# Causal attention on head pairs: two row tiles for the first scores, and one output bank used twice

**Trace summary.** One profiled execution on the slowest core, in us unless ns is written; L12 is line 12 of the kernel. 1 busy time (PEld: TensorE's weight loads), 2 busy tenths in 40 slices (PEclk: granted clock), 3 DMA queues, 4 the chain that ended last, 5 costly groups with the idle time before them and its releaser, 6 DMA issues. The chain is left out here.

```text
span 3002.1 us, 43570 instructions
## 1 busy us (share of the span) xinstructions
PE 2507.2 (84%) x13254; PEld 1088.7 (36%) x13254; DVE 2302.9 (77%) x4200; ACT 1892.0 (63%) x3760; POOL 1220.9 (41%) x1394
## 2 busy tenths in 40 slices
PE   6897799999999799969999999996846566665666
PEld 4544222222222354424444444375721111111266
DVE  7777788888888567866666666676459999999963
ACT  2212588888888511216666666604649999999764
POOL 2014534433334201528898888911732121200036
PEclk8999899999999989979999999996979999999879
DMA  3002322222233200552222222264221111111123
GB/s 101 1 1 74 100 75 75 75 75 75 75 103 91 84 1 1 178 190 73 87 88 88 90 89 86 84 210 139 78 79 42 44 41 43 42 43 33 34 73 92
DMA packets 193925, 229.11 MB, mean 76 GB/s; under 512 B 55824, under 2 KB 122128, under 8 KB 193248
## 3 DMA queue, kind: packets, MB, share of 16 engines
q1 hardware_dynamic: 158960, 193.15, 20.1%
q0 software_dynamic: 31360, 30.05, 4.0%
q10 hardware_dynamic: 3376, 3.15, 0.4%
HBM read 139.72 MB, written 87.95 MB: 76 GB/s over the span
## 5 line engine op out<-in xcount | busy, mean ns | idle before, releaser
L1350 DVE TENSOR_REDUCE neg_max<-ps 128x1 f32<-128x1024 f32 x512 | 602.1, 1220 | 98.6 <-PE ps L1243 90.9
L1323 ACT ACTIVATE prob<-ps 128x512 f32<-128x512 f32 x1024 | 556.1, 601 | 94.3 <-PE ps L1257 85.6
L2650 DVE TENSOR_REDUCE neg_max<-ps 128x1 f32<-128x1024 f32 x512 | 581.1, 1214 | 13.8 <-PE ps L2444 13.1
L2520 ACT ACTIVATE ps<-ps,neg_max 128x1024 f32<-128x1024 f32 x512 | 557.4, 1091 | 23.9 <-DVE neg_max L2650 23.1
L1530 POOL TENSOR_TENSOR acc<-acc,prob 128x512 f32<-128x512 f32 (+3 forms) x320 | 534.8, 1691 | 65.3 <-PE ps L1624 31.8
L1779 DVE CUSTOM_DVE_ANT_0 ps<-ps,mask_strip 128x512 f32<-128x512 f32 (+7 forms) x512 | 382.6, 777 | 221.8 <-PE ps L1598 221.8
L2444 PE MATMUL ps<-k_stack,q_stack 128*128 128x512 bf16 x1024 | 335.5, 415 | 234.3 <-ACT ps L2520 213.0
L1738 ACT ACTIVATE prob<-ps 128x512 f32<-128x512 f32 (+3 forms) x640 | 270.5, 473 | 210.1 <-PE ps L1612 149.7
L1257 PE MATMUL ps<-q_stack,k_stack 128*128 128x512 bf16 x1024 | 312.1, 386 | 7.1 <-DMA k_low<-k_parts 5.0
L1267 PE MATMUL ps<-prob,v 128*32 128x512 f32 x2048 | 281.4, 621 | 0.9 <-ACT prob L1323 0.7
L2444 PEld LDWEIGHTS ps<-k_stack,q_stack 128*128 128x128 bf16 x1024 | 62.8, 99 | 501.8 <-ACT ps L2520 423.0
(11 more groups left out here) (368 smaller groups left out, 3925.3 us busy)
## 6 DMA issues: line engine op xcount, KB each, us to landing
q_stack<-q_parts SPq DMA_DIRECT2D x576, 48.0 KB
k_stack<-k_parts SPq DMA_DIRECT2D x576, 48.0 KB
o_quads<-o_out SPq DMA_DIRECT2D x64, 256.0 KB
v<-v_wide SPq DMA_DIRECT2D x32, 512.0 KB
o_pairs<-o_out SPq DMA_DIRECT2D x64, 256.0 KB
num<-o_pairs SPq DMA_DIRECT2D x8, 2048.0 KB, 8.2
q_parts<-parts SPq DMA_DIRECT2D x24, 384.0 KB, 2.8
k_parts<-parts SPq DMA_DIRECT2D x24, 384.0 KB, 2.9
```

The source lines that it names most:

```text
L1323: nc.scalar.activation(prob[:, m % RING, :], ps[:, bank(m), :], ACT.Exp).then_inc(exped.sem, 1)
L1350: nc.vector.tensor_reduce(neg_max[:, i.slot(2), m:m + 1], ps[:, first:first + 2, :].rearrange("p b n -> p (b n)"), AX.X, ALU.max, negate=T ...
L2520: nc.scalar.activation(s, s, ACT.Exp, bias=neg_max[:, n % 2, qt:qt + 1], accum_out=sums[:, cols(n * KTS + qt, 1)]).then_inc(summed.sem, 1)
L2650: nc.vector.tensor_reduce(neg_max[:, n % 2, qt:qt + 1], ps[:, first:first + 2, :], AX.XY, ALU.max, negate=True).then_inc(maxed.sem, 1)
```

**Old kernel.**

| What | Value |
|---|---|
| Time, median of 3 runs | 3003.59 us (3000.12 to 3010.07) |
| Time of the profiled execution | 3004.04 us, span 3002.1 us |
| PE, DVE, ACT, POOL busy in the span | 84%, 77%, 63%, 41% |
| First scores of the stage, L1598 | 768 matmuls, 215.0 us busy, 1298.8 to 1919.9 us |
| Row maxima, L1779 | 512 operations, 382.6 us busy, 221.8 us of idle time before them |
| Exponentials, L1738 | 640 in the largest group of forms, 270.5 us busy |
| Sums on POOL, L1530 | 320 in the largest group of forms, 534.8 us busy |

**Task.**

```python
qc = jnp.einsum('bthd,dl->bthl', q, Wc)
att = jnp.einsum('bthl,bshl->bhts', qc, k) * SCALE
causal = jnp.tril(jnp.ones((Tv, Tv), dtype=bool))
att = jnp.where(causal[None, None], att, -jnp.inf)
att = jax.nn.softmax(att, axis=-1)
y = jnp.einsum('bhts,bshl->bthl', att, v).reshape(Bv, Tv, N_HEAD * LATENT)
```

**Modification.** First scores: the two heads of a pair are computed next to each other, head 0 on contraction rows 0 to 63 and head 1 on rows 64 to 127 of the array, each with 8 of the 9 part products; the second head's stack is laid out from row 64 and wraps round to row 0, with the ninth product and the shift rows there. Each head has two banks of its own, and the eight query tiles are now eight steps for both heads where there were sixteen. Second scores use all 128 rows, as before. Output: one bank instead of two. Units of work (key tile, query half) are ordered by query half; the first half is read out by ACT before the second is begun in the same bank. The list of calls in `step` is written anew to go with this, and so are the places where ACT reads outputs, sums and maxima. The load of a pair has 14 DMAs for the stacks where it had 12.

```diff
@@ -1433,15 +1433,20 @@
 
 
+PAIR_PLACES = (((0, 0, 3, 0), (1, 0, 3, 24), (2, 0, 3, 48)),
+               ((0, 0, 3, 64), (1, 0, 3, 88), (2, 0, 2, 112), (2, 2, 3, 0)))
+PAIR_SHIFT = (72, 8)
+
+
 def load_stack_pair(sp, S, i, q_stack, k_stack, loaded):
 
     b, h = i.times(2) // H, i.times(2) % H
     for n in (0, 1):
-        for r in range(PARTS):
-            rows = slice(r * PARTS * HD, (r + 1) * PARTS * HD)
+        for r, first, end, at in PAIR_PLACES[n]:
+            rows = slice(at, at + (end - first) * HD)
             q = S.q_parts[bass.ds(b, 1), r, bass.ds(h + n, 1), :, :].rearrange("b h d t -> (b h) d t")
-            sp.dma_start(q_stack[rows, n, :], q.broadcast_to([PARTS, HD, SEQ])).then_inc(loaded, 16)
-            k = S.k_parts[bass.ds(b, 1), :, bass.ds(h + n, 1), :, :].rearrange("b a h d t -> (b a) (h d) t")
+            sp.dma_start(q_stack[rows, n, :], q.broadcast_to([end - first, HD, SEQ])).then_inc(loaded, 16)
+            k = S.k_parts[bass.ds(b, 1), first:end, bass.ds(h + n, 1), :, :].rearrange("b a h d t -> (b a) (h d) t")
             sp.dma_start(k_stack[rows, n, :], k).then_inc(loaded, 16)
@@ -1452,18 +1457,19 @@
     CH = SEQ // GROUP
     VD = LATENT
-    SMALL, LARGE, S2, OB = 0, 1, 3, 6
+    S1, S2, OB = (0, 2), 4, 7
+    HALF = 64
     RING2 = 3
-    units = [(kt, c) for kt in range(KTS) for c in range(CH) if kt * P < (c + 1) * GROUP]
+    units = [(kt, c) for c in range(CH) for kt in range(KTS) if kt * P < (c + 1) * GROUP]
     NU = len(units)
-    FIRST = CH
-    ADDS = NU - FIRST
+    added_units = [u for u, (kt, c) in enumerate(units) if kt > 0]
+    ADDS = len(added_units)
     COUPLES = NU // 2
     RING = 5
-    turns = list(range(10)) + ["sums"] + list(range(10, 15)) + ["max"] + list(range(15, 2 * NU))
-    order = [3, 5, 1, 7, 2, 6, 0, 4]
+    turns = list(range(14)) + ["sums", "max"] + list(range(14, 2 * NU))
+    order = [3, 7, 0, 4, 6, 5, 2, 1]
     NQ = 2 * KTS
-    LOADS = 16 * (4 * PARTS + 1)
+    LOADS = 16 * (2 * sum(len(p) for p in PAIR_PLACES) + 1)
     NP = HEADS // 2
@@ -1496,10 +1502,10 @@
     def weights(j, u, h):
 
-        o = offset(u)
-        if u < FIRST:
-            return acc[:, j.slot(2), h, u, o:GROUP]
-        return prob[:, (u - FIRST) % RING, h, o:GROUP]
+        o, (kt, c) = offset(u), units[u]
+        if kt == 0:
+            return acc[:, j.slot(2), h, c, o:GROUP]
+        return prob[:, added_units.index(u) % RING, h, o:GROUP]
 
@@ -1587,17 +1589,18 @@
                 s.open(pe)
 
-            def first_scores(i, m):
-                qt, bank = max_banks(m)
-                maxed.wait(pe, i.times(NQ, m - 2))
-                q, k = qs[i.slot(4)], ks[i.slot(4)]
-                h = m // KTS
-                for c in range(CH):
+            def first_scores(i, g):
+                qt = order[g]
+                maxed.wait(pe, i.times(NQ, 2 * g - 1))
+                last = qt * P // GROUP
+                for c in range(last + 1):
                     n = min(GROUP, (qt + 1) * P - c * GROUP)
-                    if n > 0:
-                        op = nc.tensor.matmul(ps[:, bank + c, 0:n], q[0:STACK, h, qt * P:(qt + 1) * P],
-                                              k[0:STACK, h, c * GROUP:c * GROUP + n], start=True, stop=True)
-                op.then_inc(s1_mm.sem, 1)
+                    for h in (0, 1):
+                        rows = slice(h * HALF, (h + 1) * HALF)
+                        op = nc.tensor.matmul(ps[:, S1[h] + c, 0:n], qs[i.slot(4)][rows, h, qt * P:(qt + 1) * P],
+                                              ks[i.slot(4)][rows, h, c * GROUP:c * GROUP + n], start=True, stop=True)
+                        if c == last:
+                            op.then_inc(s1_mm.sem, 1)
 
@@ -1618,15 +1621,18 @@
                     kt, c = units[u]
                     if kt == 0:
-                        (o_read0, o_read1)[c].wait(pe, j.times(1, -1))
+                        if c == 0:
+                            o_read1.wait(pe, j.times(1, -1))
+                        else:
+                            o_read0.wait(pe, j.times(1))
                     for h in (0, 1):
                         v = vs[j.slot(4)][:, h, kt * VD:(kt + 1) * VD]
-                        nc.tensor.matmul(ps[h * VD:(h + 1) * VD, OB + c, offset(u):GROUP], v, weights(j, u, h),
+                        nc.tensor.matmul(ps[h * VD:(h + 1) * VD, OB, offset(u):GROUP], v, weights(j, u, h),
                                          start=kt == 0, stop=kt == (c + 1) * GROUP // P - 1).then_inc(pv_mm.sem, 1)
 
             def sum_up(j):
                 for h in (0, 1):
-                    wait_for_added(pe, j, NU - FIRST - 1, h)
+                    wait_for_added(pe, j, ADDS - 1, h)
                 wait_for_bank(pe, "sums", j.c + 1)
@@ -1660,53 +1666,38 @@
                             second_scores(j, u)
 
+                second(0, 3)
                 first(0)
-                second(0, 3)
-                first(1)
-                second(3, 4)
                 if three:
                     weigh(i - 3, COUPLES - 1)
-                second(4, 5)
+                second(3, 6)
+                first(1)
+                if two:
+                    weigh(j, 0)
+                second(6, 10)
                 first(2)
-                second(5, 7)
+                if two:
+                    weigh(j, 1)
+                second(10, 14)
                 first(3)
-                second(7, 8)
+                if three:
+                    sum_up(i - 3)
+                if there(n, 1):
+                    turn_shift(i - 1)
+                second(14, 17)
                 first(4)
                 if two:
-                    weigh(j, 0)
+                    weigh(j, 2)
+                second(17, 20)
                 first(5)
-                second(8, 10)
-                first(6)
-                if three:
-                    sum_up(i - 3)
-                second(10, 12)
-                first(7)
-                if two:
-                    weigh(j, 1)
-                second(12, 13)
-                first(8)
-                second(13, 15)
-                first(9)
-                if there(n, 1):
-                    turn_shift(i - 1)
-                if two:
-                    weigh(j, 2)
-                first(10)
-                second(15, 16)
-                first(11)
-                second(16, 18)
-                first(12)
-                second(18, 19)
                 if two:
                     weigh(j, 3)
-                second(19, 21)
-                first(13)
-                second(21, 22)
-                first(14)
+                second(20, 22)
+                first(6)
                 if two:
                     weigh(j, 4)
-                first(15)
                 second(22, 24)
+                first(7)
 
@@ -1727,34 +1718,36 @@
                     if there(n, 2):
                         s2_mm.wait(act, j.times(2 * NU, t))
-                        if u < FIRST:
+                        if u not in added_units:
                             sum_mm.wait(act, j.times(1, -2))
-                        elif u - RING >= FIRST:
-                            pv_mm.wait(act, j.times(2 * NU, 2 * (u - RING) + h))
-                            wait_for_added(act, j, u - FIRST - RING, h)
+                        elif added_units.index(u) >= RING:
+                            before = added_units.index(u) - RING
+                            pv_mm.wait(act, j.times(2 * NU, 2 * added_units[before] + h))
+                            wait_for_added(act, j, before, h)
                         elif n != 2:
-                            pv_mm.wait(act, (j - 1).times(2 * NU, 2 * (u + RING) + h))
-                            wait_for_added(act, j - 1, u - FIRST + RING, h)
+                            before = added_units.index(u) + ADDS - RING
+                            pv_mm.wait(act, (j - 1).times(2 * NU, 2 * added_units[before] + h))
+                            wait_for_added(act, j - 1, before, h)
                         nc.scalar.activation(weights(j, u, h), ps[:, bank(t, j.c), offset(u):GROUP],
                                              ACT.Exp).then_inc(exped.sem, 1)
-                    if t == 4 and there(n, 3):
+                    if t == 2 and there(n, 3):
                         pv_mm.wait(act, (i - 3).times(2 * NU, 2 * NU - 1))
                         read_output(i - 3, 1, o_read1, n == 3)
-                    if t == 14 and there(n, 1):
+                    if t == 13 and there(n, 3):
+                        h = i - 3
+                        sum_mm.wait(act, h.times(1))
+                        if n != 3:
+                            act.wait_ge(sums_stored, h.times(16 * 2 * CH))
+                        nc.scalar.activation(sums_out[:], ps[:, bank("sums", h.c + 1), :],
+                                             ACT.Copy).then_inc(sum_read.sem, 1)
+                    if t == 13 and there(n, 1):
                         h = i - 1
```

(31 more changed lines are left out.)

**Effect.** The edit cost 9.9% of the run time.

The changed kernel takes 3297.72 us (median of 8 runs, 3290.81 to 3302.51) against 3001.86 us before: a ratio of 1.0987, interval 1.0969 to 1.1004. The forecast was 2988 us, 2962 to 3014.

A forecast was written before the change was run, and what follows sets the result against it. PE was taken to set the pace before, and the PE-DVE round trip (18.2 us, 18.7 expected a pair) after. 3003.6 - 18 (30 pairs) + 5 (first steps) = 2990 us; predicted 2988, range 2962 to 3014 in 8 cases of 10.

The forecast's parts named there:

- the list of resources: Per pair: PE about 19.5 us and setting the pace, POOL floor 17.3 us, PE-DVE round trip 18.2 us; 18.7 us expected.
- the round trip between PE and DVE: First scores: DVE's 11.2 us plus eight handovers, 7 us, make 18.2 us a pair if PE is always there at once.
- two tiles halve the first scores' cost: First scores: a pair's 3.8 us on PE becomes 1.9 us with the two heads side by side.
- the shared banks and the new order would give back 1.3 of the 1.9 us: Steady pairs: PE must await DVE's read of both heads, so a pair takes 18.7 us, only 0.6 us less.
- The term for the first steps: First steps, only first scores at half clock: lost bank alternation costs 2 to 3 us a step, about 5 us in all.
- The prediction's strongest rival: First-score rounds: PE's in-order list and ACT's bank releases make a pair 19.6 us, kernel 3015 us; slower overall given 0.20.

**Why the prediction was wrong.**

**The main cause was missing from it.** The loss is the wait of ScalarE for the store of the output buffer. In the new order ScalarE reads the first query half after the 10th exponential of a step instead of the 20th. The store that frees the buffer is issued behind 14 stack loads and the load of v, on one queue. These loads are let go only when the step before has made its last second score, take 9.9 us to issue, and the store lands 5.4 us after its own issue: 15.3 us behind the first load, where ScalarE wants the buffer after 7.1. So ScalarE waits 8.1 us in each of 28 steps (226.7 us), and PE, DVE and POOL with it. With that store issued ahead of the loads and nothing else altered the kernel took 3027.4 us instead of 3297.7; with the order kept and a second buffer it took 3027.8. That is 270 of the 296 us lost. With the tiles undone and the late store kept it took 3332.3 us, so the tiles have no part in it.

**The step that failed** was the list of resources: the prediction counted PE, POOL, and the round trip between PE and DVE, and named ScalarE only as a releaser of banks. It took the output change (one bank, an earlier read) as costless. A read that moves forward by half a step meets a buffer whose release didn't move. The trace of before had the numbers: store issued at 1601.29 us, next read of that buffer at 1608.66. That leaves 7.4 us for a transfer that lands some 5.4 us after its issue, as the changed kernel shows, so about 2 us were to spare. The read moved forward by 9.5 us, from 16.6 to 7.1 us behind the step's first load.

**The clock was taken as unchanged.** It fell from 1.00 to 0.86 in the window from 1500 to 1600 us; in the step looked at, the wait is followed by 8 us with a mean grant of 0.61, mostly 1.2 GHz. With the wait gone a step falls by 29.43 - 19.89 = 9.54 us, 1.4 more than the wait itself; the low clock behind the wait is the likely taker, which no run tried alone.

**That two tiles halve the first scores' cost** (1.9 us of PE a pair) was right in kind and too large. With the store first, two tiles against one are worth 1.00 us a step, 34 us in all (3027.4 against 3061.2 us). In six of the eight groups of first scores a step, going from 128-row matmuls into the 64-row pair costs about 0.1 us more than going into a 72-row matmul (0.15 us for 0.06 between two starts), and going straight back costs as much once: together 0.7 of the 0.9 us that are missing. The other 0.2 is lost in the largest group, where PE waits longer for the row maxima. In the full attention of the kernel before two 64-row matmuls did run within 0.01 us of each other, but their rows in the trace didn't show what it costs to get there from 128-row matmuls. The Trainium skill ("TensorEngine Tiling (Array Packing)", "Key Properties") says that a change of tiling mode drains TensorE; by that rule such a cost is to be expected at each group, and the trace agrees where PE waits for nothing else, with 0.15 us for 0.06.

**That the shared banks and the new order would give back 1.3 of the 1.9 us** was too small. With one tile and the store first, the new order and banks take 20.89 us a step against 19.33, a loss of 1.56 us. So even without the wait the sum is 19.33 + 1.56 - 1.00 = 19.89 us, not 18.7, and the kernel 0.9% slower, not 0.5% faster. The reason given for it, PE against DVE on shared banks, is a small part: in 500 us PE's weight loads waited 57.1 us for the row maxima before and only 24.4 us with the store first. But before PE had other matmuls to go on with meanwhile (100 of 100 us busy), and now it stands: with one tile, the first group of a step starts 0.31 us after the matmul before it instead of 0.06. What grew is the waiting for ScalarE (54 us of weight-load waits in the same 500 us before, 105 with the store first). With one tile PE pauses 0.46 us for an exponential and 0.36 us for the read of the sums, neither of which it does before. These three pauses add up to 1.07 of the 1.56 us, which shows where PE stands and not yet why. Putting the two foreign users of the three-bank ring apart gained nothing (3027.7 us). What it is in the new order that makes a step 1.56 us longer stays open.

**The term for the first steps**, about 5 us for the lost alternation between banks, was of the right sign and too large: the first three steps took 61.1 us before, 63.4 in the changed kernel and 64.1 with the store first. The terms add up to 2990 us, and the forecast of 2988 is 2 us below that without a reason.

**The prediction's strongest rival**, PE and DVE waiting for one another in most of the eight groups, with ScalarE's bank releases added, named 19.6 us a step and 3015 us. Its direction came true, but by luck: the mechanism is another and the loss 26 times as large (295.9 us for 11.4). It comes close only to what is left with the store first, 19.89 us and 3027.4 us.

**What to carry to other kernels.**

When a change moves a read or a write earlier in a pipeline step, look up when its buffer is released: find the DMA that frees it, what stands ahead of it on its queue, and how long it takes to land. Slack there belongs to the costs of the change just as engine time does. A drop of the busy shares of all engines at once, as here, points to one wait in the ring; the line whose idle time ends with a DMA names it. And a packing of the array that is switched on and off eight times a step pays for the switches: here it gave 1.0 of 1.9 us.

**What the runs showed of the hardware that was not expected.**

- A stack load of 48 KB comes 0.72 us after the one before it on the queue, and those of 32 and 16 KB take 0.62 and 0.63, and 0.29 and 0.43 us. So 15 loads put 9.9 us ahead of a store whose data had long been ready (1594.31 to 1604.21 us).
- The pair of 64-row tiles starts 0.15 us after a 128-column matmul on 128 rows, a 72-row matmul 0.06 us after it. Behind a pair of 256 columns a matmul on 128 rows starts after 0.22 us, where the columns take 0.11.
- A wait of 8 to 9 us on PE is followed by 8 us with a mean granted clock of 0.61 in this stage: a 512-column matmul took 0.61 us there, and 0.39 us in a step without the wait.
